# Nine tile buffers in the second layer, raw turns on VectorE, and a new order of a fused kernel's blocks

## The chip, the cores and the metric

The kernel runs on one core of one Trainium2 chip. The metric is device time in microseconds (us), from launch to end, as the median of several runs. Engines are named as the profile names them: PE (TensorE, matrix products), DVE (VectorE), ACT (ScalarE), POOL (GpSimd) and SP (SyncE, which only issues DMAs here). Each runs its own instructions in order and waits on semaphores for the others.

## The reference

Sixteen channels are each given 128 rows of 1024 values by a sum of 64 complex modes (`taps`), to which 32 text rows are appended. Then comes a masked linear layer with residual, and a linear layer with low-rank updates for each of 8 batches (two channels apiece) with residual, both behind a normalisation:

```python
dtA = A * exp(log_dt)[:, None]                   # A = -exp(inv_A_real) + 1j * A_imag
Cc = Bc[None] * C * (exp(dtA) - 1) / A           # C is the input x
h = 2 * einsum('chn,hnl->chl', Cc, exp(dtA[:, :, None] * arange(1024))).real   # (16, 128, 1024)
h = concatenate([h, txt], axis=1)                # (16, 160, 1024)
h = h + einsum('bsk,nk->bsn', layernorm(h), weight * block_mask)
z = layernorm(h)
h = h + z @ kernel + bias + (z @ A_eff.T) @ B_eff.T + (z @ lora_A_shared.T) @ lora_B_shared.T
```

## The kernel before

Each layer works on 20 tiles of 128 rows by 1024 (`T1 = 20`): 4 of text, then 16 of taps; a tile of layer 1 holds 8 rows h of all 16 channels, a tile of layer 2 all 128 rows of one channel. The tile index t runs from 0 to 19 in layer 1 and from 20 to 39 in layer 2. All products are in split precision: three products hi x hi, hi x lo and lo x hi for one.

**Start (0 to 60 us).** Mask and weight tiles (`w0` to `w7`) are summed (`mask_sums`, `mask_weight` on DVE), centred (`center` on ACT), transposed by PE (`weight_tile`) and split into hi (ACT, `hi_weight`) and lo (DVE, `lo_weight`); POOL works out the mode constants. `mode_transposes(0, 4)` (L1284) turns them for PE, and `modes_out` evicts them. All orders are written out by hand, one list for each engine.

**Layer 1, step g (2 to 19).** PE multiplies tile g with the first weights (`product1`, chunks k = 0 to 7, 48 matmuls). In between it makes the taps of block q (`tap_products`, L1366, 16 matmuls) as the table `TAPS` says, and transposes tile g + 1 (`tile_transposes`, L1318). Block q's factors are made by DVE one step earlier: `factors` (L1060, L1067: three products) and `sums` (L1081, L1084: two), together `build`; POOL makes the fourth product `ltmp` (L589, `other_factors`) except where q is a multiple of 4. Four blocks share one group m of modes. For a group, POOL makes the raw turns and decays (`raw_turns`, L504 to L509), DVE reduces them (`turns`, L1019 to L1026), ACT takes sines and exponentials (`waves`, L693 to L720, at the steps in `WAVES`) and DVE makes `tables` (L1028 to L1047). ACT evicts the taps (`taps_out`, L730), SP stores them and loads them back as a tile (`store_taps`, `taps_tile`). ACT takes the tile's statistics (`stats`, L678 to L680), DVE ends the reciprocal root (`newton`, L1003 to L1006) and adds product and residual (`add_rows1`, L1016); SP stores the tile (`store_mid`). ACT splits the hi half of tile g + 1 (`hi_tile1`, L644), DVE the lo half (`lo_tile1`, L962), for which PE's step g + 1 waits.

In DVE's loop the order of step g is: `add_rows1(g - 1)`, the next block (with `tables` if it begins a group), `lo_tile1(g + 1)`, `turns` if due, a second block if `TAPS` has two, and at the end `newton(g)`.

**Steps 15 to 19** also prepare the second weights: ACT's queue loads the low-rank matrices (`low_rank_loads`, L771), POOL permutes them (L607), PE gates them (`a_gating`, L1435) and folds the shared part (`fold`, L1469), DVE adds the fold (`split_fold`, L1137), and the effective up-projections go through HBM (`up_d`) to `up_w` (`up_load`, L434, L436), which lies where the first weights were.

**Layer 2, step g (20 to 39).** SP loads a tile (`nat2`, L337) into one of five buffers `h_t`; tile t waits for the store of tile t - 5. ACT takes statistics (L678) and normalises (`normal`, L690), SP turns the layout by four DMAs (`hop`, L346), DVE transposes 32 x 32 blocks (`transposed`, L985), ACT and DVE split (`hi_tile2`, `lo_tile2`), PE multiplies (`product2`), turns the low-rank rows (`turn_rows`, L1541) and adds the up-projection (`up`, L1553). DVE adds the residual (`add_rows2`, L1247 to L1253), SP stores (`store_out`, L364). DVE's order in step g is `lo_tile2(g + 1)`, `transposed(g + 2)`, `add_rows2(g - 1)`, `newton(g + 3)`.

## Time and profile before

| | us |
|---|---|
| median of 3 runs (619.14 to 621.37) | 619.56 |
| the profiled run | 619.98 |
| its span, first to last instruction | 618.2 |
| PE busy in it | 573.0 |

The profile is that of one execution. The windows give, for a stretch of time, the busy time of each engine and the clock that PE was granted (1.00 is 2.4 GHz, its other level is 1.2 GHz, and a value between them is a mean over the stretch). The timelines list instructions in order of time, with start, duration and, in brackets, the idle time before and what ended it. Times are us from the start of the span.

### The profile page before, as it was taken

What the parts mean: (1) busy time and instruction counts of PE and PEld (TensorE: products, weight loads), DVE (VectorE), ACT (ScalarE), POOL (GpSimd) and SP (SyncE); (2) the same over time, 40 slices, a digit from 0 to 9 for tenths busy, and PEclk for the clock granted to TensorE, in tenths of its full rate; (3) what the DMA queues carried; (4) which work ended last, traced back from release to release, by engine and by line L of the source; (5) the groups of instructions that cost most, each with busy time, mean ns of one, the idle gap of its engine ahead of it and who ended that gap; (6) DMA issues with size and microseconds to landing.
All of it is one profiled execution on the core that took longest, in us unless ns stands there. A gap on an engine that the chain in (4) does not pass through costs nothing.

```text
span 618.2 us, 8470 instructions
## 1 busy us (share of the span) xinstructions
PE 573.0 (93%) x3270; PEld 497.7 (81%) x3270; DVE 393.3 (64%) x605; ACT 300.6 (49%) x511; POOL 100.2 (16%) x151
## 2 busy tenths in 40 slices
PE   2799999879989989999989999898899999999996
PEld 2798787768877878888865789787799999999996
DVE  6975989699899995625366886244356446445522
ACT  2788328707637633435666973333335435533310
POOL 5881071062052113034100000000000000000000
PEclk9999999979999989999999999998999999999999
DMA  8650025413352345399405597523444453454211
GB/s 318 267 173 34 35 69 165 134 71 108 103 170 94 112 150 158 125 321 306 167 35 114 151 225 158 167 74 100 135 143 118 135 148 111 138 132 140 83 54 69
DMA packets 52661, 85.17 MB, mean 138 GB/s; under 512 B 5147, under 2 KB 38299, under 8 KB 52494
## 3 DMA queue, kind: packets, MB, share of 16 engines
q1 hardware_dynamic: 50414, 80.44, 42.1%
q10 hardware_dynamic: 2208, 4.19, 2.0%
q8 instruction: 26, 0.43, 0.3%
q14 instruction: 13, 0.11, 0.1%
HBM read 42.67 MB, written 31.47 MB: 120 GB/s over the span
## 4 chain that ended last, share of the span: by engine, by line
PE 59%; DVE 16%; ACT 10%; DMA 9%; issue 4%; SPq 2%; DVEq 0%; ACTq 0%
PE acc L1341 14%; PE acc L1343 13%; PE acc L1342 13%; DMA out_dram<-h_t 3%; PE side L1366 3%; DMA q_t<-d_t 3%; PE tp L1318 3%; ACT wave L701 2%; PE tp L1341 2%; PE tp L1342 2%; PE tp L1343 2%; DVE dT L985 2%; SPq L346 1%; DMA h_t<-mid_x 1%; DVE wave L1034 1%
## 5 line engine op out<-in xcount | busy, mean ns | idle before, releaser
L1341 PE MATMUL acc<-w_hi,d_hi 128*128 128x512 f32 (+3 forms) x672 | 252.4, 376 | 17.8 <-DVE d_lo L962 12.0
L1343 PE MATMUL acc<-w_hi,d_lo 128*128 128x512 f32 (+3 forms) x672 | 244.3, 364 | 0.0
L1342 PE MATMUL acc<-w_lo,d_hi 128*128 128x512 f32 (+3 forms) x672 | 244.2, 363 | 0.0
L1341 PEld LDWEIGHTS acc<-w_hi,d_hi 128*128 128x128 f32 x672 | 129.0, 192 | 37.1 <-DVE d_lo L962 13.7
L1343 PEld LDWEIGHTS acc<-w_hi,d_lo 128*128 128x128 f32 x672 | 128.8, 192 | 19.6
L1342 PEld LDWEIGHTS acc<-w_lo,d_hi 128*128 128x128 f32 x672 | 129.0, 192 | 10.2
L985 DVE STREAM_TRANSPOSE dT<-q_t 128x1024 f32<-128x1024 f32 x20 | 45.7, 2285 | 58.4 <-DMA q_t<-d_t 58.4
L678 ACT ACTIVATE spare<-h_t 128x1024 f32<-128x1024 f32 x18 | 19.1, 1061 | 85.4 <-DMA h_t<-mid_x 85.4
L730 ACT ACTIVATE kst<-side 128x512 f32<-128x512 f32 x32 | 18.7, 596 | 65.7 <-PE side L1366 65.6
L589 POOL TENSOR_TENSOR ltmp<-c_im,lead 128x1024 f32<-128x1024 f32 x12 | 23.8, 1983 | 151.2 <-DVE left L1084 151.2
L1343 PE MATMUL tp<-w_hi,d_lo 128*128 128x256 f32 x160 | 45.2, 283 | 0.0
L1341 PE MATMUL tp<-w_hi,d_hi 128*128 128x256 f32 x160 | 45.2, 282 | 0.0
L1342 PE MATMUL tp<-w_lo,d_hi 128*128 128x256 f32 x160 | 45.2, 282 | 0.0
L644 ACT ACTIVATE d_hi<-tp 128x512 fp32r<-128x512 f32 x34 | 18.5, 597 | 36.7 <-PE tp L1318 36.4
L1342 PEld LDWEIGHTS tp<-w_lo,d_hi 128*128 128x128 f32 x160 | 30.4, 190 | 6.8
L1341 PEld LDWEIGHTS tp<-w_hi,d_hi 128*128 128x128 f32 x160 | 30.5, 190 | 6.7
L690 ACT ACTIVATE d_t<-h_t,sc 128x1024 f32<-128x1024 f32 x20 | 24.9, 1244 | 21.5 <-DVE sc L1010 21.5
L990 DVE TENSOR_TENSOR d_lo<-dT,d_hi 128x1024 fp32r<-128x1024 f32 x20 | 24.5, 1225 | 14.2 <-ACT d_hi L668 14.2
L1003 DVE RECIPROCAL sc<-sc 128x1 f32<-128x1 f32 x40 | 6.4, 160 | 41.9 <-ACT sc L680 41.3
L1366 PEld LDWEIGHTS side<-right,left 128*128 128x128 f32 x256 | 30.9, 191 | 2.2 <-issue 1.0
L962 DVE TENSOR_TENSOR d_lo<-tp,d_hi 128x512 fp32r<-128x512 f32 x34 | 21.8, 684 | 15.8 <-ACT d_hi L644 15.8
L1366 PE MATMUL side<-right,left 128*128 128x128 f32 x256 | 31.2, 275 | 0.7 <-issue 0.7
(194 smaller groups left out, 843.0 us busy)
## 6 DMA issues: line engine op xcount, KB each, us to landing
q_t<-d_t SPq DMA_DIRECT2D x80, 128.0 KB, 3.4
out_dram<-h_t SPq DMA_DIRECT2D x19, 512.0 KB, 3.2
taps<-kst SPq DMA_DIRECT2D x16, 512.0 KB, 3.3
h_t<-taps SPq DMA_DIRECT2D x16, 512.0 KB, 3.3
mid_x<-h_t SPq DMA_DIRECT2D x16, 512.0 KB, 4.7
h_t<-mid_x SPq DMA_DIRECT2D x16, 512.0 KB, 4.1
m_nat<-in_L_attn_mask_dram SPq DMA_DIRECT2D x8, 512.0 KB, 7.4
w_nat<-in_L_attn_weight_dram SPq DMA_DIRECT2D x8, 512.0 KB, 5.2
```

The lines of the kernel that those rows point to most:

```text
L589: G.tensor_tensor(ltmp[:, :, :, :], c_im[:, HS * q:HS * (q + 1), :].unsqueeze(3).to_broadcast([P, HS, CH, NA]), lead[:, 1, hs, :].unsqueez ...
L678: then(S.activation(rest[:, :], h_t[t % NH][:, :], ACT.Copy, scale=-1.0 / D, accum_out=sc[:, f, 0:1]))
L690: S.activation(d_t[t % 2][:, :], h_t[t % NH][:, :], ACT.Identity, bias=sc[:, f, 6:7], scale=sc[:, f, 5:6])\
L730: S.activation(kst[q % 2][:, 4 * b:4 * b + 4, :], side[b][:, :].rearrange("p (h b) -> p h b", b=STEP), ACT.Copy).then_inc(k_ev, 1)
L962: V.tensor_tensor(lo[:, 4 * b:4 * b + 4, :], unit_psum(u)[b][:, :].rearrange("p (k r) -> p k r", k=4), hi[:, 4 * b:4 * b + 4, :].bitcast(F ...
L985: V.transpose(dT[:, :, :].rearrange("p j (r q) -> p q j r", q=NQR), q_t[t % 2][:, :, :].rearrange("p q (k j) -> p q j k", j=KC)).then_inc( ...
L990: V.tensor_tensor(d_lo[t % 2][:, :, :], dT[:, :, :], d_hi[t % 2][:, :, :].bitcast(F32), ALU.subtract)\
L1318: ins = nc.tensor.transpose(unit_psum(u)[b][:, j * P:(j + 1) * P], src[:, k * P:(k + 1) * P], ident[:, :])
L1341: mm(dst, l_hi, r_hi, start=start, stop=False)
L1342: mm(dst, l_hi, r_lo, start=False, stop=False)
L1343: return mm(dst, l_lo, r_hi, start=False, stop=stop)
L1366: ins = mm(side[h // 4][:, (h % 4) * STEP:(h % 4 + 1) * STEP], left[q % 2][:, h, :, :].rearrange("p c a -> p (c a)"), right[q % 2][:, h, : ...
```

## The change

Layer 2 gets nine tile buffers: four more lie in the upper half of the first weights, which are dead once the last product of layer 1 is done. Which tile uses which buffer is now a table (`BUF`; `LAST` is the tile before in the same buffer). `up_load` moves up and waits chunk by chunk for the first weights (`w1_free`). In SP's loop of layer 2 the `hop` comes first, then the store, then the load of the tile five ahead. In layer 1 the pairs of blocks move to steps 12 and 14, raw turns of groups 1 to 3 move from POOL to DVE, and `newton` stands with `add_rows1` behind the next block (`refine`). The start transposes the modes before the third weight tile, and ACT and DVE take the first weights' evictions earlier. Everywhere `h_t[t % NH]` becomes `h_t[BUF[t]]`.

```diff
+        NX = 4
+        h_t += [place(f"h_t{NH + i}", [P, D], F32, W0 + (36 + 4 * i) * KB) for i in range(NX)]
...
-        TAPS = {3: (0, 1), 4: (2,), 5: (3,), 6: (4,), 7: (5,), 8: (6, 7), 9: (8,), 10: (9,), 11: (10, 11),
-                12: (12,), 13: (13,), 14: (14,), 15: (15,)}
-        WAVES = {4: 1, 7: 2, 10: 3}
+        TAPS = {3: (0, 1), 4: (2,), 5: (3,), 6: (4,), 7: (5,), 8: (6,), 9: (7,), 10: (8,), 11: (9,), 12: (10, 11),
+                13: (12,), 14: (13, 14), 15: (15,)}
+        TURNS = {3: 1, 6: 2, 10: 3}
+        WAVES = {4: 1, 7: 2, 11: 3}
...
+        RING = [NH + i for i in range(NX)] + [(T1 - 1 + i) % NH for i in range(NH)]
+        BUF = [t % NH if t < T1 + NTXT else RING[(t - T1 - NTXT) % (NH + NX)] for t in range(TILES)]
+        LAST = [max([p for p in range(t) if BUF[p] == BUF[t]], default=None) for t in range(TILES)]
...
             def nat2(t):
-                sp.wait_ge(h_out[t % NH], in_count(t - NH))
+                if LAST[t] is None:
+                    sp.wait_ge(gemm_ok, T1)
+                else:
+                    sp.wait_ge(h_out[BUF[t]], out_count(LAST[t]))
...
+            def up_load(s):
+                if s < NTXT - 1:
+                    sp.wait_ge(w1_free, 2 * s + 2)
+                else:
+                    sp.wait_ge(gemm_ok, T1)
...
                 if g >= T1 - 3:
                     nat2(g + 3)
+                if g == T1 - 1:
+                    for i in range(2):
+                        sp.wait_ge(up_out[i], 64)
+                    sp.wait_ge(bi_out, 32)
+                    up_load(0)
+                    up_load(1)
                 store_mid(g - 1)
...
             nat2(T1 + 3)
-            sp.wait_ge(gemm_ok, T1)
-            for i in range(2):
-                sp.wait_ge(up_out[i], 64)
-            sp.wait_ge(bi_out, 32)
-            up_load(0)
+            up_load(2)
             store_mid(T1 - 1)
             hop(T1 + 2)
             nat2(T1 + 4)
             hop(T1 + 3)
-            up_load(1)
+            nat2(T1 + 5)
+            up_load(3)
             hop(T1 + 4)
             store_out(T1)
-            up_load(2)
+            nat2(T1 + 6)
             for g in range(T1 + 2, TILES + 1):
                 if g + 3 < TILES:
-                    nat2(g + 3)
+                    hop(g + 3)
                 if g == TILES:
                     store_last(g - 1)
                 else:
                     store_out(g - 1)
-                if g == T1 + 2:
-                    up_load(3)
-                if g + 3 < TILES:
-                    hop(g + 3)
+                if g + 5 < TILES:
+                    nat2(g + 5)
...
             for q in range(NQ):
                 if q % QB:
                     other_factors(q)
-                if q % QB == 1 and q // QB + 1 < NM:
-                    raw_turns(q // QB + 1)
...
             center(0)
             center(1)
+            hi_weight(0)
+            hi_tile1(0)
             act.wait_ge(turn1_ok, 1)
             S.activation(par[:, 2, 0:N], par[:, 4, 0:N], ACT.Sin, scale=TWO_PI)
             S.activation(par[:, 3, 0:N], par[:, 4, 0:N], ACT.Sin, scale=TWO_PI / 2).then_inc(sin1_ok, 1)
-            hi_weight(0)
-            hi_tile1(0)
             center(2)
             hi_weight(1)
             center(3)
             hi_tile1(1)
+            modes_out(0, 4, 0)
             hi_weight(2)
-            modes_out(0, 4, 0)
...
+            def raw_turns(m):
+                dve.wait_ge(wave_ok, m)
+                for j, e0, n in ((0, 0, NB0), (1, NB0, NB1), (2, NB0 + NB1, NA)):
+                    V.tensor_tensor(turn[:, :, e0:e0 + n], over_e(modes[:, j, GR * m:GR * (m + 1)], n),
+                                    over_h(etab[:, 0, e0:e0 + n], n), ALU.mult)
+                then(V.tensor_tensor(decay[:, :, :], over_e(modes[:, 3, GR * m:GR * (m + 1)], NE),
+                                     over_h(etab[:, 1, :], NE), ALU.mult))
...
+            lo_weight(0)
             mask_weight(2)
-            lo_weight(0)
             lo_tile1(0)
             mask_sums(4)
+            lo_weight(1)
             mask_weight(3)
-            lo_weight(1)
             lo_tile1(1)
...
+            def refine(t):
+                newton(t)
+                add_rows1(t)
+
             for g in range(2, T1):
...
-                else:
-                    add_rows1(g - 1)
-                if g == 3:
+                elif g == 3:
+                    refine(g - 1)
                     factors(1)
                     lo_tile1(4)
                     sums(1)
-                    turns(1)
+                    raw_turns(TURNS[g])
+                    turns(TURNS[g])
                     build(2)
-                if g == EARLY:
+                elif g == EARLY:
+                    refine(g - 1)
                     factors(3)
                     lo_tile1(5)
                     sums(3)
-                if 4 < g < T1 - 5:
...
+                elif g < T1 - 5:
+                    blocks = TAPS[g + 1]
+                    if blocks[0] % QB == 0:
+                        tables(blocks[0] // QB)
+                        factors(blocks[0])
+                        refine(g - 1)
                         lo_tile1(g + 1)
-                        sums(first)
+                        sums(blocks[0])
+                    elif len(blocks) == 2:
+                        build(blocks[0])
+                        refine(g - 1)
+                        factors(blocks[1])
+                        lo_tile1(g + 1)
+                        sums(blocks[1])
                     else:
-                        build(first)
+                        build(blocks[0])
+                        refine(g - 1)
+                        if g in TURNS:
+                            raw_turns(TURNS[g])
                         lo_tile1(g + 1)
+                        if g in TURNS:
+                            turns(TURNS[g])
+                elif g < T1 - 2:
+                    refine(g - 1)
...
                     for n in range(3):
                         split_fold(5 + n)
+                        if n == 0:
+                            refine(g - 1)
                         up_lo(n)
...
-                if g < T1 - 2:
-                    newton(g)
...
                 if g + 2 < TILES:
                     transposed(g + 2)
+                if T1 + 1 < g and g + 3 < TILES:
+                    newton(g + 3)
                 if g > T1:
                     add_rows2(g - 1)
-                if T1 + 1 < g and g + 3 < TILES:
-                    newton(g + 3)
...
             tile_transposes(1)
-            weight_tile(2)
-            block_sums(4)
             pe.wait_ge(m03_ok, 1)
             mode_transposes(0, 4)
+            block_sums(4)
+            weight_tile(2)
             quarter(0, 0)
...
+                    elif g == T1 - 1:
+                        ins.then_inc(w1_free, 1)
...
-                        if k == (5 if g == EARLY else 2):
+                        if k == {3: 2, EARLY: 5}.get(g, 3):
                             for q in TAPS.get(g, ())[0:1]:
                                 tap_products(q)
```

## Rows read from the trace of the kernel before

**Rows 1.** The page, part 1: busy us, share of span, instructions of each engine
```profile
PE 573.0 (93%) x3270; PEld 497.7 (81%) x3270; DVE 393.3 (64%) x605; ACT 300.6 (49%) x511; POOL 100.2 (16%) x151
```

**Rows 2.** Windows: us; PE, PEld, DVE, ACT, POOL busy; PEclk granted; DMA share, GB/s
```profile
0.00:60.00 60.00, 44.04 (x321) 42.70 (x322) 42.54 (x77) 42.08 (x71) 37.40 (x107) 1.00 0.54 197
118.00:136.00 18.00, 12.34 (x50) 10.01 (x49) 17.72 (x22) 3.20 (x8) 6.62 (x4) 0.81 0.32 106
170.00:230.00 60.00, 54.05 (x289) 46.01 (x288) 58.60 (x68) 31.83 (x55) 15.84 (x8) 0.97 0.41 132
318.00:332.00 14.00, 12.29 (x33) 6.11 (x33) 8.44 (x19) 8.92 (x17) 0.00 (x0) 0.88 0.27 75
394.00:406.00 12.00, 9.51 (x50) 8.34 (x49) 2.52 (x8) 4.50 (x9) 0.00 (x0) 0.86 0.56 158
420.00:450.00 30.00, 25.53 (x147) 22.66 (x146) 12.34 (x24) 10.42 (x18) 0.00 (x0) 0.94 0.41 115
450.00:610.00 160.00, 160.00 (x996) 145.40 (x995) 76.94 (x149) 60.46 (x106) 0.00 (x0) 1.00 0.39 115
```

**Rows 3.** Timelines of ACT, DVE, PE around step 5 [idle before <- releaser]
```profile
110.04 0.41 ACT L701 ACTIVATE wave<-turn 64x256 f32<-64x256 f32 x1
...
114.54 0.16 DVE L1003 RECIPROCAL sc<-sc 128x1 f32<-128x1 f32 x1 [5.30 <-ACT sc L680]
...
116.62 1.82 DVE L1034 TENSOR_TENSOR wave<-wave,decay 128x512 f32<-128x512 f32 x2
...
121.13 1.22 DVE L1060 TENSOR_TENSOR right<-wave 128x1024 f32<-128x1024 f32 x1
...
125.68 1.28 DVE L962 TENSOR_TENSOR d_lo<-tp,d_hi 128x512 fp32r<-128x512 f32 x2
...
127.02 0.80 PE L1341 MATMUL acc<-w_hi,d_hi 128*128 128x512 f32 x1 [5.66 <-DVE d_lo L962]
```

**Rows 4.** Timelines of DVE and PE in step 18
```profile
319.29 0.16 DVE L1003 RECIPROCAL sc<-sc 128x1 f32<-128x1 f32 x1 [2.15 <-ACT sc L680]
...
322.10 1.10 PE L1469 MATMUL tp<-bs_st,as_st 96*128 96x512 f32 x2 [1.61 <-DVE w_raw L1137]
```

**Rows 5.** Timelines of SP's DMA issues, DVE and ACT in early layer 2
```profile
367.60 2.48 SPq L346 DMA_DIRECT2D q_t<-d_t  x4
...
379.12 4.14 SPq L434 DMA_DIRECT2D up_w<-up_d  x3
...
388.30 0.42 DVE L1247 TENSOR_TENSOR h_t<-acc,h_t 128x256 f32<-128x256 f32 x1 [3.43 <-PE side L1553]
...
392.70 1.06 ACT L678 ACTIVATE spare<-h_t 128x1024 f32<-128x1024 f32 x1 [9.49 <-DMA h_t<-mid_x]
...
396.55 1.24 ACT L690 ACTIVATE d_t<-h_t,sc 128x1024 f32<-128x1024 f32 x1 [1.09 <-DVE sc L1010]
```

**Rows 6.** Timeline of DVE: a 512-element product of SBUF operands
```profile
68.41 0.69 DVE L1046 TENSOR_TENSOR lead<-lead,lead 128x512 f32<-128x512 f32 x1
```

**Rows 7.** Timeline of PE: the tap products of steps 13 and 14
```profile
241.15 1.95 PE L1366 MATMUL side<-right,left 128*128 128x128 f32 x16
...
254.75 1.95 PE L1366 MATMUL side<-right,left 128*128 128x128 f32 x16
```

**Rows 8.** Timelines of POOL and DVE where both work on SBUF
```profile
131.29 5.19 POOL L506 TENSOR_TENSOR turn<-modes,etab 128x256 f32<-128x256 f32 x3
136.44 2.90 POOL L508 TENSOR_TENSOR decay<-modes,etab 128x1024 f32<-128x1024 f32 x1
...
137.49 2.93 DVE L1084 TENSOR_TENSOR left<-left,ltmp 128x1024 f32<-128x1024 f32 x1
...
202.13 2.08 DVE L1060 TENSOR_TENSOR right<-wave 128x1024 f32<-128x1024 f32 x1
```

**Rows 9.** Timelines of POOL and PE: the low-rank copies and their first use
```profile
279.44 2.20 POOL L607 COPY a_nat<-a_nat 128x1024 f32<-128x1024 f32 x1
...
283.74 0.55 PE L1435 MATMUL side<-g,q_t 128*128 128x64 f32 x4
```

More of the change, by code:

```diff
@@ L102, in build_fusion_layer @@
         AXT = [after(f"axt{i}", [KX, P], F32R) for i in range(2)]
+        assert at["end"] <= W0 + 36 * KB
         S0 = W0 + 64 * KB
@@ L199, in build_fusion_layer @@
         m_in = [sem(f"m_in{i}") for i in range(NMK)]
-        h_in = [sem(f"h_in{i}") for i in range(NH)]
-        h_out = [sem(f"h_out{i}") for i in range(NH)]
+        h_in = [sem(f"h_in{i}") for i in range(NH + NX)]
+        h_out = [sem(f"h_out{i}") for i in range(NH + NX)]
         q_in = [sem(f"q_in{i}") for i in range(2)]
```

81 lines of the change are left out of this document (39 added, 42 removed).

## The prediction, made before the change was built

> **What bounds it now.** I read the page's head first: TensorE (PE) is busy for 573.0 us of the span of 618.2 [rows 1], so only the 45 us in which it idles, and the time that it runs below full clock, can be won. The windows by stage say where these lie [rows 2]. In the first 60 us PE works 44.04. From 118 to 136 us it idles 18.00 - 12.34 = 5.66, and its granted clock is 0.81, a mean over stretches at 1.2 and at 2.4 GHz: another 0.19 x 18 = 3.4 us. From 170 to 230 it idles 5.95, plus 0.03 x 60 = 1.8 of clock. From 318 to 332 (step 18, the fold of the low-rank weights) 1.71 plus 1.7. From 394 to 406 2.49 plus 1.7, and from 420 to 450 4.47 plus 1.8 (early second layer). From 450 to 610 PE never idles. So layer 1 holds 16.8 us (11.6 idle, 5.2 clock), step 18 3.4, layer 2 10.5.
>
> Then the timelines say what is waited for. In layer 1 it is DVE's in-order queue: at the end of step 4 `newton` sat 5.30 us for ACT's statistics, with `tables` and `factors` queued behind it though their input was there at 110.45, and PE then waited 5.66 us for the `d_lo` at that queue's end [rows 3]. In step 18 `newton` waited 2.15 us in front of the fold's sum, and PE 1.61 for that [rows 4]. In layer 2 ACT waited 9.49 us for a tile's load [rows 5], which the code holds back until the store of the tile five before has landed.
>
> **Layer 2: nine buffers.** Tiles 24 to 27 now load into the dead half of the first weights once the last layer-1 product is done, tile 28 and on behind stores that are long over. Tile 25's load stands right behind the `hop` of tile 23, whose issues ended at 370.08; ACT was free for that tile at 392.70 - 9.49 = 383.21 [rows 5]. That leaves it 13 us to land, and each later one about a step of 12, so PE runs this part as it runs 450 to 610, without a hole. `newton` moves ahead of `add_rows2`: statistics and `newton` took 392.70 to 396.55, 3.85 us, so from 383.21 they end at 387.06, and the sum that they now precede could begin at 388.30 in any case, since it waited for PE [rows 5]. That costs nothing while loads are early (rival below for late ones). Gain 10.5. Against it: on SP, eight issues for `up_w` now stand ahead of `store_mid(18)` and the `hop` of tile 21. Three of them took 4.14 us in the trace [rows 5], so the hop may go out up to some 5 us late, and the last halves of the second weights stand behind it on DVE. In front of them DVE and SP have slack of their own, so I take 0.5 lost, bounds 0 and 3. Net **10.0**, from 7 to 10.5.
>
> **Layer 1: the order on DVE.** Prices: a 1024-element product of SBUF operands 1.22 us, some 1.14 from start to start [rows 3], 512 elements 0.69 [rows 6]; so a block (five such) 5.7, `tables` 116.62 to 121.13 = 4.5, `newton` with `add_rows1` 114.54 to 116.62 = 2.1, `lo_tile1` 1.3 [rows 3]; a PE step 254.75 - 241.15 = 13.6 [rows 7], some 1.8 more with two tap products. Raw turns are three products of 256, 512 and 256 elements and one of 1024. No row shows them on DVE; on POOL they took 5.19 + 2.90 [rows 8]. On DVE the long one is 1.14, the three some 1.3 by the 512-element row: 2.5. Bounds 2.3 (by elements alone) and 8.1 (POOL's time); I take 2.5, since all else of this kind on DVE runs as those rows.
>
> What they free: while POOL ran them and its `ltmp`, products on DVE were stretched, the worst from 1.22 to 2.93 [rows 8]. What stays is POOL's `ltmp`, which starts when `sums` of the block before ends. Where `refine` follows those sums it hides; where a build or the raw turns follow, it doesn't: the raw turns of step 3 and blocks 5, 9 and 13. Price between 0.86 (2.08 against 1.22) and 1.71 (2.93) [rows 8]; I take 1.7, as the overlap is whole. By the Trainium skill (SBUF — State Buffer, Who interferes with whom) a VectorE operation with two SBUF inputs and a GpSimd operation that reads SBUF lock each other out for the whole instruction, whichever starts first; that would be all of an `ltmp`, an estimate of 0.3 more for each lock and 600.5 for the sum. The rows stay below it, and the sum goes by the rows.
>
> I carried DVE's queue forward with these durations, PE's start of each step being the later of its own work and `lo_tile1`:
> - Steps 5 and 6: the 5.30 goes, since `newton` now stands behind `tables` and `factors`; step 3 adds 2.5. Of 5.66, 2.7 is left (1.9 at step 5, 0.8 at 6). On SP `store_mid` waits for the same later `add_rows1`, and with it store and reload of the next taps, now one chunk later on PE too; they land 2 to 5 us ahead of need.
> - Step 7: block 5 with its lock 7.4, refine 2.1, raw turns 2.5, `lo_tile1` 1.3, begun about 2 us late: 1.6 left.
> - Steps 8 to 13: one block a step, `tables(2)` and `tables(3)` without turns beside them; no wait but 0.4 at step 12.
> - Step 14: block 13 with its lock 7.4, refine 2.1, factors of 14 3.4, `lo_tile1` 1.3, begun 1.7 late: 2.1. Then block 15 waits for tap product 13 to free its buffer, and what DVE has left (block, refine, `lo_tile1`: 9.1) exceeds what PE has left (8.3): 0.7 at step 15.
> - Step 16: with two tap products in step 14, ACT's statistics and the low-rank loads behind them on its queue go out some 3.5 us later against PE. POOL's last copy of them ended at 281.64, PE used it at 283.74 [rows 9]: 2.1 of slack against 3.5, with more DMA traffic beside it. 2.0 of wait, bounds 0 and 4.
>
> Left 7.5 + 2.0 of 16.8: net **7.3**. If no lock bites and the low-rank loads come in time, 14; if two of the waits bring the clock down as well (1.7 each, as the stretch from 318 to 332 lost with 1.71 of idle time [rows 2]) and the low-rank wait is 4, 2.
>
> **Step 18.** The fold's first sum now runs before `newton`; the next stands behind `refine` and ACT's late eviction, about 0.9 us of wait. Of 3.4, **2.5** (0 to 3.4).
>
> **Early projections.** Two evictions pass a table load and a mask product on ACT and DVE; the first tiles reach PE about 1 us earlier, but `hi_tile1(1)` now waits for a later `center(3)`, which pushes the mask sums by about 1 us and opens a hole behind the first quarter. PE idles 16 us there either way [rows 2]. I take **0**, from -2 to +1.
>
> **Sum.** 10.0 + 7.3 + 2.5 + 0 = 19.8 of 618.2: a span of 598.4. The profiled run took 619.98, 1.8 more than its span and 0.4 above the median of 619.56, so about 600 us.
>
> **Rivals.**
> - No lock, no late load: locks and low-rank copies cost nothing. Layer 1 gives 14, step 18 3.4: 592. For it: one overlapped product lost only 0.86 [rows 8]. Against: blocks 5, 9 and 13 follow the sums directly.
> - DVE becomes the bound of layer 1: it is busy 17.72 of 18 us from 118 to 136 and 58.60 of 60 from 170 to 230 [rows 2], and takes on 7.5 of raw turns. If these run nearer to POOL's price, the 7.3 is gone: 607. Against: those shares hold the stretched products, which go away.
> - The change doesn't do what it says: the loads stand in SP's one queue behind `hop` and `store_out`, each waiting for ACT or DVE. If they go out no earlier, layer 2 keeps its 10 us: 610. Against: the load of tile 25 stands ahead of any store of layer 2.
> - Slower: in layer 2 `newton(g+3)` ahead of `add_rows2(g-1)` closes a ring: a late load delays statistics, `newton`, the sum of an earlier tile, its store, and so a later load. It decides where loads land more than about 1.2 us (388.30 - 387.06) after ACT is free for them. Before, late loads cost 10.5 over some five steps, 2.1 a step; kept up over the 17 steps from 23 to 39 that is 36 in place of 10.5: 620 - 9.8 + 25 = 635. Against: loads lead by a step.
>
> **Numbers.** Forecast 0.64, no lock 0.15, DVE bound 0.10, loads as late as before 0.06, ring 0.05. A measurement of this kernel can tell about 0.5% (3 us) from no change. All cases but the ring end below 616.5; of the ring a weak form (0.02) lands near 619.6, the rest above. The range from 590 to 609 holds the forecast and the first two rivals with the bounds of their terms, and leaves out the last two.
>
> **What would show it.** Right: no PE wait for `d_lo` over 2.2 us; no `newton` wait of 5 us in front of `tables`; raw turns on DVE in 2.3 to 2.8 where POOL is still; products of blocks 5, 9 and 13 stretched to some 2.5 to 3; PE without a hole from the second step of layer 2 to the end, and ACT's `L678` not waiting for loads there; a hole of about 2 us before the low-rank gating; step 15 on PE 9 to 10 us earlier than before. Wrong: a hole in each step of layer 2 with `newton` in front of the sum, or DVE without idle time from step 3 to 14 and PE waiting in most of them.

## The result, and the profile after

The changed kernel takes 610.87 us (median of 4 runs, 608.87 to 612.4), the kernel before, run beside it, 620.37 (619.14 to 621.37): ratio 0.985, 95% interval 0.9815 to 0.988. So it is faster, by 9.5 us, half of the 19.8 that were forecast; 600.0 was too low, and 610.87 lies above the range (590 to 609). The profiled execution is the fastest of the four: 608.87, with a span of 606.8, 11.4 below the span before.

The same 3270 products keep TensorE busy for 565.9 us in place of 573.0 [rows 1], and its idle time falls from 45.2 (618.2 - 573.0) to 40.9. The page after, part 1:

```profile
PE 565.9 (93%) x3270; PEld 492.3 (81%) x3270; DVE 397.7 (66%) x617; ACT 300.9 (50%) x511; POOL 79.0 (13%) x139
```

The windows after, where [rows 2] stood, and two new stretches, 282 to 287 and 355 to 365 (columns: stretch, length, then busy us of PE, PEld, DVE, ACT and POOL, granted clock of PE, DMA share and GB/s):

```profile
0.00:60.00 60.00, 42.47 (x312) 41.24 (x313) 41.57 (x74) 40.72 (x69) 37.24 (x107) 0.94 0.54 195
118.00:136.00 18.00, 17.27 (x93) 14.44 (x92) 17.65 (x23) 6.77 (x13) 3.79 (x2) 1.00 0.26 87
170.00:230.00 60.00, 59.22 (x317) 50.41 (x316) 56.91 (x71) 32.13 (x55) 9.00 (x4) 1.00 0.33 107
282.00:287.00 5.00, 5.00 (x21) 4.27 (x21) 2.01 (x2) 0.89 (x4) 3.28 (x4) 0.66 0.97 303
318.00:332.00 14.00, 13.71 (x49) 7.45 (x50) 10.04 (x26) 10.75 (x20) 0.00 (x0) 1.00 0.40 107
355.00:365.00 10.00, 6.26 (x29) 5.50 (x28) 7.47 (x7) 5.29 (x8) 0.00 (x0) 0.83 0.98 250
394.00:406.00 12.00, 12.00 (x76) 10.95 (x75) 6.10 (x11) 5.09 (x9) 0.00 (x0) 1.00 0.43 116
420.00:450.00 30.00, 30.00 (x190) 27.32 (x189) 16.79 (x30) 13.63 (x25) 0.00 (x0) 1.00 0.45 134
450.00:600.00 150.00, 150.00 (x936) 136.41 (x935) 69.37 (x133) 52.44 (x92) 0.00 (x0) 1.00 0.38 109
```

The reader sees the old holes closed (118 to 136, 170 to 230, 394 to 450), and two places where something new is lost: work at a mean clock of 0.66 from 282 to 287, and 3.74 us without work and a clock of 0.83 from 355 to 365. The timeline of PE after says what is waited for there (in brackets the idle time before the instruction and what ended it). The rows at 62.59, 298.66, 328.90 and 369.90 wait for little or nothing; they are marks of the same work in every kernel of this study:

```profile
62.59 1.23 PE L1344 MATMUL side<-ident,x_dup 128*128 128x128 f32 x8 [0.80 <-DVE c_im L1020]
...
110.63 0.50 PE L1389 MATMUL acc<-w_hi,d_hi 128*128 128x512 f32 x1 [1.73 <-DVE d_lo L986]
125.23 0.50 PE L1389 MATMUL acc<-w_hi,d_hi 128*128 128x512 f32 x1 [0.73 <-DVE d_lo L986]
140.74 0.50 PE L1389 MATMUL acc<-w_hi,d_hi 128*128 128x512 f32 x1 [1.63 <-DVE d_lo L986]
...
209.78 0.50 PE L1389 MATMUL acc<-w_hi,d_hi 128*128 128x512 f32 x1 [0.78 <-DVE d_lo L986]
...
241.74 0.50 PE L1389 MATMUL acc<-w_hi,d_hi 128*128 128x512 f32 x1 [2.48 <-DVE d_lo L986]
258.43 0.50 PE L1389 MATMUL acc<-w_hi,d_hi 128*128 128x512 f32 x1 [0.99 <-DVE d_lo L986]
...
281.07 0.63 PE L1483 MATMUL side<-g,q_t 128*128 128x64 f32 x4 [2.85 <-issue]
...
298.66 1.04 PE L1366 MATMUL tp<-ident,h_t 128*128 128x128 f32 x8
...
328.90 1.04 PE L1366 MATMUL tp<-ident,h_t 128*128 128x128 f32 x8
...
360.96 0.64 PE L1389 MATMUL acc<-w_hi,d_hi 128*128 128x320 f32 x1 [3.74 <-DVE w_lo L1196]
...
369.90 0.38 PE L1591 MATMUL side<-ident,xt 128*98 128x128 f32 x2
```

Between those marks a time is split into five parts: the **start** (to the second group of products of `x_dup`), **layer 1** to the transposes of tile 18 (the low-rank wait is in it), **step 18** with the fold (to the transposes of tile 19), **steps 19 and 20** (to the first `turn_rows`, L1591) and **layer 2** (to the end). Each row is one profiled execution; rows other than the first two belong to the experiments below.

| us | start | layer 1 | step 18 | steps 19, 20 | layer 2 | span |
|---|---|---|---|---|---|---|
| before | 61.6 | 238.1 | 33.2 | 36.4 | 248.9 | 618.2 |
| after | 62.6 | 236.1 | 30.2 | 41.0 | 236.9 | 606.8 |
| e1_hop_first | 63.9 | 238.8 | 30.2 | 44.3 | 239.3 | 616.5 |
| e2_old_start | 61.0 | 237.0 | 30.2 | 41.4 | 237.0 | 606.6 |
| e3_lowrank_early | 63.8 | 234.3 | 30.2 | 39.9 | 237.0 | 605.2 |
| e4_refine_first | 62.9 | 234.0 | 30.3 | 41.1 | 236.9 | 605.1 |
| e5_old_up | 64.8 | 239.1 | 30.2 | 36.8 | 237.0 | 608.0 |
| e6_one_up | 63.7 | 236.0 | 30.2 | 37.1 | 237.1 | 604.0 |
| e7_five_buf | 62.5 | 235.4 | 30.2 | 41.4 | 273.4 | 643.0 |
| e8_five_buf_old_newton | 63.7 | 236.4 | 30.2 | 42.5 | 244.6 | 617.4 |
| e9_pool_raw | 63.6 | 233.0 | 30.3 | 42.4 | 236.9 | 606.2 |
| e10_all | 62.0 | 229.7 | 30.2 | 37.0 | 237.0 | 595.9 |
| e11_old_refine | 63.8 | 238.9 | 30.2 | 40.9 | 237.0 | 610.8 |
| e12_old_taps | 63.2 | 231.0 | 30.2 | 41.1 | 237.0 | 602.6 |
| e13_raw_and_taps | 62.6 | 228.9 | 30.2 | 42.1 | 237.0 | 600.9 |
| e14_best | 61.9 | 233.3 | 30.2 | 36.6 | 237.1 | 599.1 |
| e15_best_raw_dve | 60.9 | 229.7 | 30.2 | 37.0 | 237.0 | 594.8 |
| e16_best_no_first | 62.6 | 228.8 | 30.2 | 36.6 | 237.1 | 595.2 |

One column needs care. Layer 1 runs the same code in seven of these kernels (after, e1, e2, e5 to e8), and takes 235.4 to 239.1, mean 237.0. The waits in it are nearly the same: PE idles 12.4 to 13.8 us there in all seven (mean 13.0; before 14.1). The rest is the clock, granted at 0.97 to 0.99 in the mean, which falls behind the waits in some executions more often than in others. Two lengths of that column can lie 3.7 us apart with nothing changed, so PE's idle time in the same stretch is given with them below; it is the steadier reading.

### The profile page after: what moved, and what is told of

It reads as the page before. It is cut to its first block, busy times and chain, and to the rows that moved or that the text cites. A ratio compares the mean times of both kernels' runs of the same rounds, so it can differ in the third digit from the quotient of the medians.

```text
span 606.8 us, 8471 instructions
## 1 busy us (share of the span) xinstructions
PE 565.9 (93%) x3270; PEld 492.3 (81%) x3270; DVE 397.7 (66%) x617; ACT 300.9 (50%) x511; POOL 79.0 (13%) x139
## 4 chain that ended last, share of the span: by engine, by line
PE 67%; DVE 23%; issue 4%; DMA 3%; ACT 2%; SPq 1%; DVEq 0%; ACTq 0%
PE acc L1389 16%; PE acc L1391 16%; PE acc L1390 16%; DVE rtmp L1091 3%; PE tp L1389 3%; PE tp L1390 3%; PE tp L1391 3%; DVE d_lo L986 3%; DVE right L1091 2%; PE side L1414 2%; DVE right L1112 2%; DVE left L1115 2%; DVE h_t L1040 2%; DMA m_nat<-in_L_attn_mask_dram 1%; PE tp L1366 1%
## 5 line engine op out<-in xcount | busy, mean ns | idle before, releaser
L1389 PEld LDWEIGHTS acc<-w_hi,d_hi 128*128 128x128 f32 x672 | 127.7, 190 | 31.9 <-DVE d_lo L986 11.5
L615 POOL TENSOR_TENSOR ltmp<-c_im,lead 128x1024 f32<-128x1024 f32 x12 | 26.1, 2175 | 171.6 <-DVE left L1115 171.6
L921 ACT ACTIVATE xs<-acc 128x64 fp32r<-128x64 f32 x16 | 3.6, 223 | 69.9 <-PE tp L1391 69.9
L1390 PEld LDWEIGHTS tp<-w_lo,d_hi 128*128 128x128 f32 x160 | 30.3, 190 | 6.8
L1389 PEld LDWEIGHTS tp<-w_hi,d_hi 128*128 128x128 f32 x160 | 30.2, 189 | 6.6
L1312 DVE TENSOR_TENSOR xs<-acc,xs 128x32 fp32r<-128x32 f32 x16 | 3.1, 191 | 47.9 <-ACT xs L921 47.9
```

The costliest lines, as they stand in the source:

```text
L615: G.tensor_tensor(ltmp[:, :, :, :], c_im[:, HS * q:HS * (q + 1), :].unsqueeze(3).to_broadcast([P, HS, CH, NA]), lead[:, 1, hs, :].unsqueez ...
L1389: mm(dst, l_hi, r_hi, start=start, stop=False)
L1390: mm(dst, l_hi, r_lo, start=False, stop=False)
```

## The experiments

**Step 20: what holds the hop of tile 21.** The new hole waits for `w_lo`, which stands on DVE behind the transposition of tile 21, which waits 3.93 us (at 357.50) for the hop. The timelines of SP and DVE after:

```profile
344.20 1.28 SPq L377 DMA_DIRECT2D up_w<-up_d  x3
...
345.86 1.24 SPq L377 DMA_DIRECT2D up_w<-up_d  x3
...
347.47 0.35 SPq L342 DMA_DIRECT2D mid_x<-h_t  x1
348.27 2.57 SPq L366 DMA_DIRECT2D q_t<-d_t  x4
...
357.50 2.06 DVE L1009 STREAM_TRANSPOSE dT<-q_t 128x1024 f32<-128x1024 f32 x1 [3.93 <-DMA q_t<-d_t]
```

The same issue and the same transposition before:

```profile
352.21 2.53 SPq L346 DMA_DIRECT2D q_t<-d_t  x4
...
357.71 2.37 DVE L985 STREAM_TRANSPOSE dT<-q_t 128x1024 f32<-128x1024 f32 x1 [0.19 <-DMA q_t<-d_t]
```

SP is not late: it issues the hop at 348.27, 3.9 us earlier than before (352.21), just as the transposes of tile 19 come 3.95 earlier. But the hop needs 9.2 us to land (348.27 to 357.50), where it needed 5.5 before (352.21 to 357.71). Ahead of it lie six loads of 256 KB for `up_w` (three make a slab of 0.75 MB) and a store of 512 KB, and from 348 to 357 the DMA engines are busy throughout (share 1.01 to 1.02). The first experiment puts the two loads behind that hop.

```diff
-                if g == T1 - 1:
-                    up_load(0)
-                    up_load(1)
                 store_mid(g - 1)
...
                 if g == T1 - 1:
                     hop(g + 2)
+                    up_load(0)
+                    up_load(1)
```

> The first two up-projection loads go out behind the hop of tile 21 instead of ahead of it. Theory (the loads' transfers slow the hop, which was issued in time): the hop lands within 6 us of its first issue instead of 9.2, PE's wait of 3.74 us in step 20 falls to 0.6 or less and the clock stays at 2.4 GHz there: 4.5 to 5.4 us less than the changed kernel. Rival 1 (the hop is slowed by the tile store and the tile load, which were there before): still 9 us, less than 1 us gained. Rival 2 (the loads then compete with the next hop or tile load): the wait moves to step 21 or 22, 1 to 3 us gained.

It took 615.02 (613.5 to 618.57, 10 runs; ratio to before 0.993, 0.991 to 0.996): slower than the changed kernel, so the expectation fails. The hop of tile 21 did what the theory said, but the one behind it paid: rival 2 had the place right, and even it had forecast a gain. Its timelines of SP, DVE and PE:

```profile
352.27 2.53 SPq L366 DMA_DIRECT2D q_t<-d_t  x4
354.97 1.41 SPq L377 DMA_DIRECT2D up_w<-up_d  x3
...
356.76 1.24 SPq L377 DMA_DIRECT2D up_w<-up_d  x3
...
357.84 2.35 DVE L1008 STREAM_TRANSPOSE dT<-q_t 128x1024 f32<-128x1024 f32 x1 [0.27 <-DMA q_t<-d_t]
...
358.76 1.37 SPq L377 DMA_DIRECT2D up_w<-up_d  x3
...
360.94 2.49 SPq L366 DMA_DIRECT2D q_t<-d_t  x4
...
375.00 2.06 DVE L1008 STREAM_TRANSPOSE dT<-q_t 128x1024 f32<-128x1024 f32 x1 [2.69 <-DMA q_t<-d_t]
...
377.16 0.68 PE L1590 MATMUL side<-ident,xt 128*98 128x128 f32 x2 [7.89 <-DVE xt L1311]
```

Tile 21's hop lands in 5.6 us, tile 22's, now behind three slabs (2.25 MB) and a load and a store of 0.5 MB each, in 14.1, and PE waits 7.89. That gave a better theory: not the order of one hop and the loads, but the bytes ahead of any hop in SP's one queue. Two more kernels test it. One spreads the loads as the kernel before did, the other takes away one slab of the two:

```diff
# e5_old_up
             nat2(T1 + 3)
-            up_load(2)
+            up_load(0)
...
-            up_load(3)
+            up_load(1)
             hop(T1 + 4)
             store_out(T1)
             nat2(T1 + 6)
+            up_load(2)
...
+                if g == T1 + 2:
+                    up_load(3)
# e6_one_up
                     up_load(0)
-                    up_load(1)
...
             nat2(T1 + 5)
+            up_load(1)
             up_load(3)
```

> All four loads of the up-projection's weights go back to the places of the kernel before: slab 0 behind the load of tile 23, slab 1 behind the hop of tile 23, slab 2 behind the store of tile 20, slab 3 behind the store of tile 21; all else stays as changed. Theory (bytes in the one queue: two slabs are 1.5 MB, some 6 us at the 250 GB/s of that stretch, and whatever is issued behind them lands that much later; putting them right behind the hop of tile 21 only handed the delay to the hop of tile 22): spread out as before, the hop of tile 21 lands in some 5.5 us in place of 9.2 and that of tile 22 in some 7.5 in place of 14; the hole of 3.7 us at step 20 goes, and no new one comes at step 21: 605 to 606. Rival 1 (the bytes must pass somewhere, layer 2 has no room for them either): a hole of 3 to 5 us moves behind step 22: 609 to 612. Rival 2 (the hop is late for another reason, as the store of tile 18 ahead of it): the hole at step 20 stays, 610.

> Of the two slabs of the up-projection's weights that are loaded ahead of the store of tile 18 and the hop of tile 21, the second goes behind the hop of tile 23; slab 0 stays in front. Theory (the hop waits for the bytes ahead of it in the one queue): 0.75 MB less, some 3 us at 250 GB/s, so the hop lands some 3 us sooner after its issue (6 to 6.5 us in place of 9.2) and TensorE's wait at step 20 falls from 3.7 to under 1: 606 to 608. Rival (any load of these weights at that place holds the hop, one as much as two): the wait stays over 3 us, 610.

e5 took 606.17 (605.54 to 610.07, 5 runs, of which the slowest is the one in the table; ratio 0.9805, 0.976 to 0.985), e6 605.24 (604.38 to 606.11, 2 runs; ratio 0.9775, 0.973 to 0.982). In both the hop of tile 21 lands in 5.5 to 5.6 us, PE waits 0.3 to 0.4 at step 20, and steps 19 and 20 take 36.8 and 37.1 in place of 41.0. The row of e6, whose hop was issued at 349.22:

```profile
354.82 2.36 DVE L1009 STREAM_TRANSPOSE dT<-q_t 128x1024 f32<-128x1024 f32 x1 [0.29 <-DMA q_t<-d_t]
```

So 0.75 MB less ahead of the hop is worth 3.6 us of its landing, some 210 GB/s: the loads ahead of the hop are the cause, and both of e5's rivals and e6's are out. (Whether bytes or packets count, these edits don't tell, since both go together.) The slab that stays in front in e6 costs the hop nothing against e5: it was issued at 345.17, 4.05 us ahead of the hop, and at that rate it takes 3.6 us, by this estimate. What counts is what is still in flight when the hop goes out. The Trainium skill (DMA: Bandwidth & Descriptors, Two DMAs through the same engine are not ordered) says that within one queue of a DMA engine descriptors start in order, but are pipelined. The rows agree with the first part: a hop that was issued earlier landed later, by what stood in front of it.

**Layer 2: buffers, and the ring.** The prediction's slower rival was that `newton` ahead of `add_rows2` closes a ring once tiles load late. Two kernels take the four buffers away, one with the new place of `newton`, one with the old. SP's loads of layer 2 then stand three tiles ahead again, in front of the store, with the hop behind it, as in the kernel before:

```diff
# e7_five_buf, and e8_five_buf_old_newton as well
-        NX = 4
+        NX = 0
...
-            nat2(T1 + 5)
...
-            nat2(T1 + 6)
             for g in range(T1 + 2, TILES + 1):
                 if g + 3 < TILES:
-                    hop(g + 3)
+                    nat2(g + 3)
...
-                if g + 5 < TILES:
-                    nat2(g + 5)
+                if g + 3 < TILES:
+                    hop(g + 3)
# e8_five_buf_old_newton only
                 if g > T1:
                     add_rows2(g - 1)
+                if T1 + 1 < g and g + 3 < TILES:
+                    newton(g + 3)
```

> Five tile buffers as before, with the loads of layer 2 behind the stores of the tiles five earlier; newton ahead of the sum in layer 2, the early loads of the up-projection's weights and all of layer 1 stay as changed. Theory (the nine buffers carry the gain of layer 2): holes come back between 380 and 450, 12 us lost, about 622. Ring rival of the prediction (newton ahead of the sum lets late loads feed on themselves): waits of about 2 us in most steps of layer 2, 635 to 645. Rival 3 (layer 2 gained from the earlier loads of the up-projection's weights, not from buffers): 611 to 613.

> As the kernel with five buffers, and newton back behind the sum in layer 2. Theory (the place of newton matters little): within 2 us of the kernel with five buffers, about 622. Ring rival: 10 to 25 us faster than that one.

e7 took 645.62 (645.02 to 646.23, 2 runs; ratio 1.044), e8 618.04 (617.32 to 620.78, 8 runs; ratio 0.999, 0.997 to 1.002). The theory held for e8 and failed for e7: the ring is real. One turn of it in e7's timelines of SP, ACT, DVE and PE:

```profile
407.16 0.35 SPq L357 DMA_DIRECT2D h_t<-mid_x  x1
...
410.56 1.06 ACT L700 ACTIVATE spare<-h_t 128x1024 f32<-128x1024 f32 x1 [7.93 <-DMA h_t<-mid_x]
...
413.34 0.16 DVE L1025 RECIPROCAL sc<-sc 128x1 f32<-128x1 f32 x1 [2.35 <-ACT sc L702]
...
414.40 0.42 DVE L1293 TENSOR_TENSOR h_t<-acc,h_t 128x256 f32<-128x256 f32 x1
...
416.11 0.58 SPq L397 DMA_DIRECT2D out_dram<-h_t  x1
...
416.23 0.58 PE L1387 MATMUL acc<-w_hi,d_hi 128*128 128x288 f32 x1 [4.12 <-DVE h_t L1299]
...
426.07 0.33 SPq L357 DMA_DIRECT2D h_t<-mid_x  x1
```

A late load, late statistics, `newton`, only then the sum of an earlier tile, its store, and behind that store's landing the next load, 18.9 us after the last. Layer 2 takes 273.4 in place of 236.9: 36.5 more, where the prediction priced the ring at 36. That the totals agree is partly luck: the price was 2.1 us in each of 17 steps, while e7 shows four waits of 3.5 to 4.8, then smaller ones, and a clock of 0.95 over the stretch (PE idles 28.9 us in it in place of 4.7). With the old place of `newton` the same five buffers lose 244.6 - 236.9 = 7.7. So the new place of `newton` needs the buffers. Whether the buffers need it is not shown, as no run has nine buffers with the old place. And e8, with neither, is already 248.9 - 244.6 = 4.3 shorter in layer 2 than the kernel before: of the 12.0 that layer 2 gained, 4.3 came without the buffers, from a part of the change that no run singles out.

**Layer 1: which part pays.** Three kernels undo one part each, and one undoes two:

```diff
# e9_pool_raw: on POOL, behind other_factors(q); raw_turns taken off DVE
+                if q % QB == 1 and q // QB + 1 < NM:
+                    raw_turns(q // QB + 1)
# e11_old_refine: DVE's loop, each refine(g - 1) up to step 17 taken out
+                if 2 < g < T1 - 2:
+                    add_rows1(g - 1)
...
+                if g < T1 - 3:
+                    newton(g)
# e12_old_taps
-        TURNS = {3: 1, 6: 2, 10: 3}
-        WAVES = {4: 1, 7: 2, 11: 3}
+        TAPS = {..., 8: (6, 7), 9: (8,), 10: (9,), 11: (10, 11), 12: (12,), 13: (13,), 14: (14,), 15: (15,)}
+        TURNS = {3: 1, 6: 2, 9: 3}
+        WAVES = {4: 1, 7: 2, 10: 3}
# e13_raw_and_taps: e9_pool_raw and e12_old_taps together
```

> Raw turns go back to GpSimd, right behind its product of blocks 1, 5 and 9; the rest stays as changed. Theory (2.5 us of VectorE's own time cost less than GpSimd's 8 us, in which VectorE's products are stretched and turns must wait): VectorE's products beside them are stretched to 2 to 3 us, TensorE's waits for d_lo in steps 5 to 7 and 11 to 12 grow by 2 to 5 us in all: 613 to 616. Rival 1 (raw turns were hidden on GpSimd, and on VectorE they cost what the locks cost): 610 to 612. Rival 2 (they cost more on VectorE): 606 to 609.

> In layer 1 newton goes back to the end of a step and the sum of rows to the head of the next, up to step 17; the rest stays as changed. Theory (newton at the end of step 4 waits for ScalarE's statistics in front of tables): a wait of about 5 us for sc comes back in front of tables 1, and TensorE's wait at step 5 is about 5 us in place of 1.7, with the clock drop behind it: 613 to 616. Rival (the statistics of the changed kernel come early enough, what helped was the other order around it): waits of under 2 us, 610 to 612.

> The pairs of blocks stand at steps 8 and 11 again, as in the kernel before, with raw turns and turns of mode group 3 in step 9; the rest stays as changed. Theory (the pair in step 14 pushes ScalarE's statistics and the low-rank loads back, and blocks 13 to 15 crowd VectorE there): the waits at steps 14 and 15 (2.5 and 1.0) and the one for the low-rank copies (2.9, with 1.5 of clock) go, while new waits of 1 to 3 us in all come at steps 8 to 12: 605 to 608. Rival (a pair costs the same wherever it stands, and the low-rank copies wait for the queue of loads): 610 to 612.

> Raw turns back on GpSimd and the pairs of blocks back at steps 8 and 11; of layer 1 only the place of newton and the sum of rows stays as changed. Theory (two separate costs: some 2.5 us of VectorE's time for the raw turns, and some 5 us for the pair in step 14 with the low-rank copies behind it): 602 to 603, and the stretch from step 1 to the transposes of step 17 about 228.5 us in place of 236.1. Rival (one and the same crowding of VectorE, relieved by either): 604 to 605, stretch 231.

| | median us (runs) | ratio to before | layer 1, us | PE idle in it, us |
|---|---|---|---|---|
| after | 610.87 (4) | 0.985 (0.9815 to 0.988) | 235.4 to 239.1 in seven kernels | 12.4 to 13.8 |
| e9_pool_raw | 609.27 (4) | 0.985 (0.9815 to 0.988) | 233.0 | 10.9 |
| e11_old_refine | 612.75 (4) | 0.990 (0.987 to 0.993) | 238.9 | 15.3 |
| e12_old_taps | 604.48 (4) | 0.976 (0.9735 to 0.979) | 231.0 | 10.4 |
| e13_raw_and_taps | 603.55 (4) | 0.975 (0.973 to 0.977) | 228.9 | 8.7 |

Raw turns (e9): the theory falls by its sign. On VectorE they took the 2.5 us that were forecast where POOL is still, and in step 3, beside POOL's `ltmp`, 4.2 (91.27 to 95.55). The timeline of DVE after:

```profile
91.27 3.11 DVE L1046 TENSOR_TENSOR turn<-modes,etab 128x256 f32<-128x256 f32 x3
94.30 1.21 DVE L1048 TENSOR_TENSOR decay<-modes,etab 128x1024 f32<-128x1024 f32 x1
...
127.36 1.22 DVE L1091 TENSOR_TENSOR right<-wave 128x1024 f32<-128x1024 f32 x1
128.49 2.98 DVE L1091 TENSOR_TENSOR rtmp<-wave 128x1024 f32<-128x1024 f32 x1
...
136.87 1.35 DVE L1046 TENSOR_TENSOR turn<-modes,etab 128x256 f32<-128x256 f32 x3
138.14 1.22 DVE L1048 TENSOR_TENSOR decay<-modes,etab 128x1024 f32<-128x1024 f32 x1
```

In e9 POOL works 8 us from 130.24, and the rest of block 5 on DVE beside it is stretched by no more than 1.7 us in all (1.64, 2.08 and 1.64 in place of 1.22):

```profile
131.28 1.64 DVE L1093 TENSOR_TENSOR left<-c_re,lead 128x1024 f32<-128x1024 f32 x1
132.85 2.08 DVE L1107 TENSOR_TENSOR right<-right,rtmp 128x1024 f32<-128x1024 f32 x1
134.85 1.64 DVE L1110 TENSOR_TENSOR left<-left,ltmp 128x1024 f32<-128x1024 f32 x1
```

So on POOL the raw turns cost VectorE less than the 2.5 us that they take there. The total does not tell them apart (the medians differ by 1.6 and their intervals are the same); the layer-1 columns do: the length by 2.4 against the lowest of the seven kernels, PE's idle time by 2.1 against their mean, and by 1.7 between e12 and e13, which differ in the raw turns alone. So rival 2 is right in its sign, at a cost of some 2 us, with a median just above its 606 to 609. The new place of `newton` (e11): a wait of 2.95 us for statistics comes back in front of `tables(1)`, and PE waits 3.77 one step later than named (step 6, 0.73 in the changed kernel), less than the 5 expected. The kernel is 1.9 us slower, at 612.75 just below the expected range, and the two intervals overlap: the sign fits, and PE's idle time of 15.3 with it, but the size in the total is not settled. The pairs (e12): PE's waits at steps 14 and 15 and the one for the low-rank copies are gone, PE works all of 240 to 300, and smaller waits of 1.05, 1.64 and 0.99 come at steps 8, 10 and 11. It is 6.4 us faster than the changed kernel, a little more than the theory had it (605 to 608). Both undone (e13) give 228.9 in layer 1, as the theory of separate costs had it, though the total, 603.55, lies between the theory and the rival.

**Three small terms.**

```diff
# e2_old_start: orders of before on PE, DVE and ACT in the start, as here on PE
-            pe.wait_ge(m03_ok, 1)
-            mode_transposes(0, 4)
-            block_sums(4)
             weight_tile(2)
+            block_sums(4)
+            pe.wait_ge(m03_ok, 1)
+            mode_transposes(0, 4)
# e3_lowrank_early: ACT, step 14
+                if g == T1 - 6:
+                    low_rank_loads()
                 for q in TAPS.get(g, ())[1:]:
                     taps_out(q)
# e4_refine_first: DVE
+                        if blocks[0] % QB == 1:
+                            refine(g - 1)
                         build(blocks[0])
-                        refine(g - 1)
+                        if blocks[0] % QB != 1:
+                            refine(g - 1)
```

> The start in the order of the kernel before, on PE, ACT and DVE. Theory (the early projections cost time, since a late eviction on ACT holds back two mask sums): the transposes of tile 2 begin at 53.45 us as before instead of 54.47, and the whole is 1.0 us shorter. Rival (what the start loses is made up by a later slack): tile 2 is 1 us earlier, and step 15 or the end is not.

> The low-rank loads go out on ACT's queue ahead of the eviction of the second taps of step 14, some 3 to 4 us earlier. Theory (they are late because of that second tap product and the statistics behind it): PE's wait of 2.85 us in step 16 falls to 0.5 or less and the clock doesn't fall: 3 to 4.3 us less. Rival (the loads themselves are slow, beside the stores and loads of taps 13 and 14): the POOL copies begin as late as before, less than 1 us gained.

> In the steps whose block follows directly on the sums of a group's first block (5, 9, 13), newton and add_rows1 go ahead of the block, so that POOL's ltmp runs beside an operation with a PSUM operand. Theory (the lock costs 1.76 us in each of these and is on the path in steps 7 and 14): no DVE product over 1.3 us there, PE's waits of 1.63 and 2.48 us fall to 0.3 and 0.9, 3 to 3.5 us less. Rival (add_rows1 then waits for PE, and the block behind it is late): a wait of DVE for PE in front of blocks 9 or 13, gain under 1 us or a loss.

They took 607.71 (ratio 0.9795, 0.9745 to 0.984), 607.34 (0.980, 0.976 to 0.984) and 606.51 (0.978, 0.974 to 0.982), four runs each. The start: the mark is at 61.0, and over all kernels of the table it is at 63.4 in the mean of the twelve with the new order and at 61.7 in the six with the old, so the new order costs 1.7 us. PE idles as long up to the mark in either group (17.5 and 17.4 in the mean); its granted clock there is 0.92 to 0.97 in all twelve and 1.00 in four of the six, so the loss goes with the clock. Tile 2 is transposed at 52.88 in place of 54.47, 0.6 earlier than expected. The loads one place earlier: the wait of 2.85 at the gating falls to 0.19, one of 0.87 comes at 275.75 instead. `refine` first: the waits at steps 7 and 12 go, that at step 14 falls only to 1.94 where 0.9 was expected, and layer 1 takes 234.0.

**Together.** Four of the single edits in one kernel, and three with the pairs of before as well:

```diff
# e10_all: e5_old_up, e2_old_start, e3_lowrank_early, e4_refine_first
# e14_best: e5_old_up, e2_old_start, e12_old_taps, e9_pool_raw, e4_refine_first
# e15_best_raw_dve: e14_best without e9_pool_raw
# e16_best_no_first: e14_best without e4_refine_first
```

> Four edits together: loads of the up-projection's weights at the places of before; the start's order on TensorE, VectorE and ScalarE as before; the low-rank loads one place earlier on ScalarE's queue; refine ahead of build for blocks 5, 9 and 13. Theory (the four holes are separate and each costs what its wait and the clock behind it show: 5, 1.6, 2.3 and 1.5 to 2): 600 to 601. If the medians of the single runs add up: 595 to 597. Rival (the time saved in front of one wait is waited for at the next one, since loads and ScalarE set the pace): 603 to 606.

> Raw turns on GpSimd, pairs at steps 8 and 11, refine ahead of build for blocks 5, 9 and 13, loads of the up-projection's weights and the start's order as before. Theory (separate costs): 594 to 596. Rival (the raw turns on GpSimd now run beside the build of those blocks, whose products they stretch, and the gain of either order is lost): 597 to 599.

> As the one with raw turns on GpSimd, but with raw turns on VectorE. Theory (VectorE pays 2.5 us for them where it sets the pace, in steps 6 to 11): 1 to 3 us slower than that one, 596 to 598. Rival (no difference): within 0.5 us of it.

> Raw turns on GpSimd, pairs at steps 8 and 11, loads of the up-projection's weights and the start's order as before; build ahead of refine as changed. Theory (the lock on blocks 5, 9 and 13 costs 1.7 each where VectorE sets the pace): 1 to 2 us slower than with refine ahead, 595.5 to 598. Rival (no difference): within 0.5 us of it.

e10 took 597.96 (597.65 to 599.06; ratio 0.9675, 0.964 to 0.971), e14 600.79 (ratio 0.969), e15 596.86 (596.1 to 598.57; 0.964, 0.962 to 0.966), e16 597.16 (596.1 to 597.44; 0.964, 0.962 to 0.9655), four runs each. e10 came out between what separate holes and what the sum of the single medians had led to expect. e15 and e16, which can't be told apart, are 3.6% faster than the kernel before and some 14 us faster than the changed one. For the last three the expected order fell: e14 was to be the fastest and is the slowest, beyond even its rival. The two edits cancel here: with `refine` first, `ltmp` runs beside it and costs DVE nothing, but POOL's raw turns then fall on the whole of the block behind it. What DVE's products lose to POOL in this block is 3.4 us in e14 (the rows and 0.43 before them) and 3.5 in e16 (1.76 beside `ltmp`, 1.7 beside the raw turns), so nothing is won. Why e14 is slower than e16, and not just equal, no run singles out; PE idles 9.8 us in its layer 1 in place of 8.5. e14's timeline of DVE:

```profile
130.26 2.08 DVE L1093 TENSOR_TENSOR left<-c_re,lead 128x1024 f32<-128x1024 f32 x1
132.25 1.64 DVE L1107 TENSOR_TENSOR right<-right,rtmp 128x1024 f32<-128x1024 f32 x1
133.82 2.94 DVE L1110 TENSOR_TENSOR left<-left,ltmp 128x1024 f32<-128x1024 f32 x1
```

## Why the forecast was twice the gain

By the prediction's own steps; "measured" is before less after in the profiled pair, layer 1 split at the start of step 15 on PE (264.24 before, 258.43 after).

| step | forecast, us | measured, us |
|---|---|---|
| early projections (start) | 0 (-2 to +1) | -1.0 |
| layer 1 to step 15 (16.8 lost before, 7.5 left) | 9.3 | 6.8 |
| low-rank wait, step 16 | -2.0 (-4 to 0) | -4.8 |
| step 18 | 2.5 | 3.0 |
| loads of `up_w` ahead of the hop, step 20 | -0.5 (-3 to 0) | -4.6 |
| layer 2, nine buffers | 10.5 | 12.0 |
| sum | 19.8 | 11.4 |

Of the 8.4 us that are missing, 4.1 belong to step 20, 2.8 to the low-rank wait, 2.5 to layer 1 and 1.0 to the start; step 18 and layer 2 give 2.0 back.

- **Step 20 is the step that failed.** The prediction counted issues on SP ("the hop may go out up to some 5 us late") and set the slack of DVE and SP against them. The hop went out in time; its bytes waited behind up to 2 MB of others, and took 3.7 us longer to land. The wait of 3.74 and the fallen clock behind it (the 0.83 above) cost 4.6, outside the term's bounds (0 to 3). e5 and e6 show it from two sides.
- **The low-rank wait was mis-sized**, 4.8 where at most 4 was allowed. That the loads would be issued later against PE was foreseen, as 3.5 us; it was 2.8 (0.78 us ahead of step 15 before, 263.46 to 264.24; 2.04 behind it after, 258.43 to 260.47). But the loaded matrix reached POOL 12.1 us after its issue (260.47 to 272.60), before 9.6 (263.46 to 273.05), and behind the wait of 2.85 PE ran at 0.66 of its clock from 282 to 287, 1.7 us that the term left out (it stands only in the lower bound of layer 1). That the pair in step 14 is the cause is shown by e12, where the wait is gone; e3, which issues the loads earlier beside the same pair, leaves 0.19 and 0.87 of it. Why the transfer itself took 2.5 us longer, no run singles out. The row of POOL after:

```profile
272.60 4.28 POOL L631 COPY q_t<-a_nat 128x1024 f32<-128x1024 f32 x2 [25.78 <-DMA a_nat<-in_L_ffn_lora_A_dram]
```

- **Layer 1 to step 15: the mechanism was right, the size off.** Six waits were forecast as 1.9, 0.8, 1.6, 0.4, 2.1 and 0.7, and came as 1.73, 0.73, 1.63, 0.78, 2.48 and 0.99. A wait also makes its step some 0.3 longer: from 110.63 to 125.23 less the 0.73 is 13.9, and so is the step behind it, where [rows 7] have 13.6. With that for all six, 8.3 + 1.8 = 10.1 are left, in place of 7.5. The wait of 2.48 is over the 2.2 that the prediction named as its limit, and step 15 begins 5.8 us earlier on PE, not 9 to 10. The lock was priced at 1.7 and took 2.98 - 1.22 = 1.76. What the prediction had not asked is whether the parts of the change were worth their price: raw turns at 2.5 us and locks at 1.7 each were both taken as the way to a gain, and e9, e12 and e13 show PE idle for less time in layer 1 without the raw turns on VectorE (1.7 to 2.1 us) and without the new pairs (2.7). The stretched products that the raw turns were to free cost 1.7 us in e9, less than the 2.5 paid for it.
- **Early projections:** -1.0 in this pair, -1.7 in the mean, within the bounds. The hole behind the first quarter that was named is there (PE waits 2.56 us for a mask sum at 31.48), but in the mean PE idles no longer than in the old order; the difference goes with the clock.
- **Step 18 and layer 2** came as forecast, a little better. PE has no hole from the second step of layer 2 on. The size of layer 2 is in part luck: the prediction put all of it down to the buffers, and e8 has 4.3 of the 12.0 without them.
- **The rivals.** Neither the missing lock nor tile loads as late as before came about. A layer 1 bound by DVE did not come by its condition (raw turns near POOL's price), but what it forecast did: nearly all of the 7.3 is gone, 2.0 are left in this pair, and PE waits for DVE in six steps. The ring did not come, and e7 shows that with five buffers it does.
- **The range.** The lower bounds of the prediction's own terms (7, 2, 0 and -2) add up to 7 us, that is to 612.6. The range stopped at 609, and the result lies between the two.

The median stands 2.0 above the profiled run. With means over the kernels that share a part (start -1.7, layer 1 238.1 - 237.0 = 1.1, step 18 3.0, steps 19 and 20 36.4 - 41.4 = -5.0 over the ten kernels with both slabs in front, layer 2 12.0) the sum is 9.4, close to the 9.5 of the medians. Layer 1, with 7.3 net the second largest term of the forecast, gave 1.1.

## What to carry to other kernels

When DMA issues are moved ahead of others on one queue, price the bytes and not only the issues: what stands behind lands later by the bytes still in flight over the rate of that stretch, though its own issue is early. When a change has parts that are meant to help each other, undo them one at a time: here the new place of `newton` costs 28 us without the buffers, while with them PE has no hole left in layer 2, and two other parts cost more than they save. Cut the time at marks of the same work, and take several kernels that share a part and PE's idle time beside the length: so a difference of 1.7 us shows that no total can tell.

## What the runs showed of the hardware

- The lock goes both ways, and the second product pays, not the first. POOL's `ltmp` after, at the block whose DVE rows stand above:

```profile
127.58 2.81 POOL L615 TENSOR_TENSOR ltmp<-c_im,lead 128x1024 f32<-128x1024 f32 x1 [21.58 <-DVE left L1115]
135.03 1.96 POOL L615 TENSOR_TENSOR ltmp<-c_im,lead 128x1024 f32<-128x1024 f32 x1 [4.63 <-DVE left L1115]
```

  `right` began at 127.36, 0.22 earlier, and ran 1.22 us as ever; `ltmp` took 0.85 more than alone, and DVE's next product 1.76 more, until `ltmp` was done. The Trainium skill (SBUF — State Buffer, SBUF: two separate sides) says that of a VectorE operation with two SBUF inputs and a GpSimd operation that reads SBUF, whichever starts first holds the other out for its whole instruction. These rows agree within 0.2 us (held until `right` ended at 128.58 and then 1.96 long, `ltmp` would end at 130.54; it ended at 130.39), and show why the price seen on DVE is 1.76 and not the full 1.96: `rtmp` began at 128.49, some 1.9 us before that end, and ended 1.08 us behind it, at 131.47.
- The clock fell behind a wait in one execution and did not behind an equal one in another. In front of step 14 PE waited 2.48 us both in the changed kernel and in e2_old_start; from 240 to 262 its granted clock was 1.00 in the first and 0.92 in the second, which is 1.8 us (0.08 x 22), about the 1.6 that the second had won in the start.
